# The end of an AdaLN block with attention and a mixture of experts: expert pairs one per shared step, kept split weights, last tiles stored one by one

## The chip, the cores and the metric

The kernel runs on one core of a Trainium2 chip. The metric is the device time of one execution in microseconds (us), the median of several runs. Five engines work side by side, each through its own list of instructions in order: TensorE (PE, matmuls; its weight loads are shown as PEld), VectorE (DVE), ScalarE (ACT), GpSimd (POOL) and SyncE (SP), which here only issues DMAs. They wait for one another through semaphores.

## What is computed

```python
def _L0_ffn_ref(...):
    E, K = (32, 4); F, FS = (352, 1408); CAP = 64
    probs = jax.nn.softmax(x @ Wr, axis=-1)
    topw, topi = jax.lax.top_k(probs, K)
    topw = topw / jnp.sum(topw, axis=-1, keepdims=True)
    shared = silu(x @ Wsg) * (x @ Wsu) @ Wsd
    shared = shared * jax.nn.sigmoid(x @ Wse)
    ...
    xe = jnp.zeros((E, CAP, h), x.dtype).at[sel, posc].add(x[tok] * valid[:, None])
    g = silu(jnp.einsum('ech,ehf->ecf', xe, Wg))
    u = jnp.einsum('ech,ehf->ecf', xe, Wu)
    ye = jnp.einsum('ecf,efh->ech', g * u, Wd)
    y_pair = ye[sel, posc] * (w * valid)[:, None]
    out = shared.at[tok].add(y_pair)
...
h = _layernorm(x, axis=-1) * (1 + ca) + sa
x = x + ga * _L0_attn_ref(h, ...)
h = _layernorm(x, axis=-1) * (1 + cb) + sb
x = x + gb * _L0_ffn_ref(h, ...)
```

x has 2 x 1024 tokens of 512 values. Each token goes to its 4 best of 32 experts, each of which takes at most 64 tokens in the order in which they come; a shared feed-forward network of hidden size 1408 serves all tokens.

## The kernel before

The attention (L483 and on) takes the first 670 us. All that the change touches, but for two lines at the end of the attention's SP program, is in `finish` (L1101 and on).

The 2048 tokens are 16 tiles of 128 (TT), in 8 router pairs of two tiles (PR) and 4 chunks of 4 tiles (CH, QC). The shared network's hidden size is cut in 11 columns of 128 (FT). A shared step n (0 to 43, NS) is one column for one chunk: `gate_up(n, 0)` (12 matmuls to `ps_gate`), `gate_up(n, 1)` (12 to `ps_up`) and, for the step before, `down(n - 1)` (12 to the four `ps_acc` banks, one per tile of the chunk). I call 12 such matmuls a block. There are three products for each because the f32 values are split in a high and a low part. The weights of a step, 768 KB, are loaded by SP to `w_raw` (two buffers), ACT makes the high part `w_h` of them (L1673) and DVE the low part `w_l` (L1878), both with three buffers; that is `split(n)`, which ACT and DVE do for step n+1 at the start of step n, ACT after `down(n - 2)`. DVE then makes `gu` (L2010) from `ps_up` and ACT's `sil`, ACT its high part `gu_h` (L1740), DVE its low part `gu_l` (L2014).

All engines walk through the same points g = 3n, 3n+1, 3n+2, the places behind the three blocks of step n on PE, and at each point do what is due there:

- the router pairs: projection of the attention's result, norm, router, top 4, slots of the tokens; POOL then sends the rows of h to the experts' memory `xe_d` (L1444, eight indirect DMAs per pair);
- the experts, two at a time (pair e, 0 to 15), in four stages at the points STARTS[e] to STARTS[e]+3: stage 0 transposes the tokens (L1571), stage 1 gate and up (L1580, 32 matmuls), stage 2 transposes the product (L1586), stage 3 down (L1594, 12 matmuls); ACT then copies the rows and SP stores them to `ye_d`. Gate and up weights (2816 KB) have two buffers, and SP issues pair e+2 once stage 1 of pair e is done; the down weights (1024 + 384 KB) have one, and SP issues pair e+1 once stage 3 of pair e is done;
- the combination of tile t in two halves (HALF_AT): POOL has gathered the tile's 4 expert rows per token (L1465, four indirect DMAs, buffers for four tiles), ACT makes the first weighted row (L1679), DVE adds two more in the first half, and in the second adds the last (L1885), multiplies by `gb` (L1897) and adds `rest` (L1901), which is the tile's residual plus shared part as stored in `res_d`; SP stores the result. For the last chunk DVE adds to `res` instead (L1904);
- `add_shared(c)` at point 33(c+1)+2: DVE multiplies each `ps_acc` bank of the chunk by its gates (L1915) and adds it to `res` (L1919). `down` of the new chunk's first step waits until all four banks are read.

At step 11(c+1)+1, ahead of the points of that step, SP runs `store_res(c)` and `load_res(c+1)`: it waits for add_shared, stores four `res` tiles, waits until they have landed, and loads the residuals of the next chunk. In step 34 it then issues the first two `rest` loads. SP issues nothing else while it waits. Before, STARTS runs from 40 to 94 with distances of 3 or 4 points (6 of the 15 are 3), the last stage 3 stands at point 97, and the halves of the tiles stand at points 102 to 131. After the last step `add_shared(3)` follows, and SP stores the four last tiles.

## Time and profile before

| | |
|---|---|
| median of 3 runs | 1313.67 us (1312.86 to 1315.15) |
| profiled execution, its own time | 1313.53 us |
| its span | 1311.8 us |
| mean granted clock of TensorE | 0.961 |

```profile
PE 1232.2 (94%) x6120; PEld 764.5 (58%) x6120; DVE 758.3 (58%) x1378; ACT 545.9 (42%) x925; POOL 529.9 (40%) x341
PE   4998999999999999999978999979999999995996
PEclk7995999999999999999988999989999999997998
DMA  6613223333233332224044673559879798927550
```

The first line gives each engine's busy time, its share of the span and the count of its instructions. The others cut the span into 40 slices of 32.8 us: the busy share of PE in tenths, the clock granted to it in tenths of full speed (2.4 GHz), and the mean busy share of the 16 DMA engines. The slices from the 27th to the 36th are the experts' stretch, the last four the tail.

### The profile page before, as it was taken

The numbers are of one execution on the slowest core, as the hardware profiler recorded it, in microseconds if no ns is written. First come the engines' busy times: TensorE is split into PE (matmuls) and PEld (weight loads), VectorE is DVE, ScalarE is ACT, GpSimd is POOL, SyncE is SP. The second block draws the span as 40 slices with busy tenths as digits, with TensorE's granted clock in tenths as the row PEclk, the third lists the DMA queues.
The fourth block names the chain that finished last, engine by engine and source line by source line (L and its number), as shares of the span: only waits on it lengthen the run. The fifth ranks groups of instructions, "written<-read, shape, count | busy, mean of one in ns | idle before, by whom it ended". The sixth has DMA issues, their size and how long they took to land. (4 is left out here: it accounts for less than half of the span.)

```text
span 1311.8 us, 17373 instructions
## 1 busy us (share of the span) xinstructions
PE 1232.2 (94%) x6120; PEld 764.5 (58%) x6120; DVE 758.3 (58%) x1378; ACT 545.9 (42%) x925; POOL 529.9 (40%) x341
## 2 busy tenths in 40 slices
PE   4998999999999999999978999979999999995996
PEld 2774555555555555554347888856566666664774
DVE  6627666666666666667847877752222422224987
ACT  2520555555555555556625545522222222221432
POOL 2131456666666666557720444450000000026771
PEclk7995999999999999999988999989999999997998
DMA  6613223333233332224044673559879798927550
GB/s 250 239 37 92 57 66 74 74 74 70 71 74 74 75 74 66 66 54 126 26 141 135 214 231 104 177 186 387 317 267 356 269 383 321 335 104 256 172 169 32
DMA packets 79470, 206.40 MB, mean 157 GB/s; under 512 B 22902, under 2 KB 31734, under 8 KB 74520
## 3 DMA queue, kind: packets, MB, share of 16 engines
q1 hardware_dynamic: 68760, 195.80, 45.1%
q0 software_dynamic: 10624, 9.50, 2.5%
q8 instruction: 49, 0.80, 0.3%
q14 instruction: 37, 0.30, 0.1%
HBM read 163.71 MB, written 41.16 MB: 156 GB/s over the span
## 5 line engine op out<-in xcount | busy, mean ns | idle before, releaser
L765 POOL TENSOR_TENSOR acc<-probs 128x1024 f32<-128x1024 f32 x126 | 298.6, 2391 | 189.0 <-PE ps_o L859 185.8
L975 DVE TENSOR_REDUCE mx<-ps_s 128x1 f32<-128x512 f32 x512 | 317.1, 683 | 89.1 <-PE ps_s L811 87.7
L950 ACT ACTIVATE probs<-ps_t 128x512 f32<-128x512 f32 x512 | 271.1, 599 | 143.6 <-PE ps_t L829 126.5
L811 PE MATMUL ps_s<-stack 96*128 96x512 f32 x512 | 220.6, 453 | 5.2 <-issue 3.9
L829 PE MATMUL ps_t<-stack 98*128 98x512 f32 x512 | 206.5, 414 | 3.1 <-ACT probs L950 3.1
L811 PEld LDWEIGHTS ps_s<-stack 96*128 96x128 f32 x512 | 98.1, 196 | 102.4 <-DVE mx L975 62.4
L829 PEld LDWEIGHTS ps_t<-stack 98*128 98x128 f32 x512 | 96.3, 190 | 69.8 <-ACT probs L950 41.3
L840 PE MATMUL ps_o<-probs,v_all 128*32 128x512 f32 x1024 | 136.4, 605 | 0.0
L1457 POOL MEMSET e_gu<- 128x4096 f32 x1 | 3.5, 3522 | 274.2 <-PE ps_b L1580 274.2
L1740 ACT ACTIVATE gu_h<-gu 128x512 fp32r<-128x512 f32 x44 | 27.8, 632 | 172.2 <-DVE gu L2010 172.2
L1444 POOL DMA_INDIRECT xe_d<-h,slot_i x64 | 73.3, 1145 | 58.9 <-DVE slot_i L1874 41.8
L1878 DVE TENSOR_TENSOR ws_l<-ws_raw,ws_h 128x1536 fp32r<-128x1536 f32 x44 | 77.1, 1752 | 31.8 <-ACT ws_h L1673 31.8
L1545 PE MATMUL ps_gate<-h2h,ws_h 128*128 128x512 f32 x176 | 74.7, 424 | 22.1 <-DVE ws_l L1878 20.0
L1465 POOL DMA_INDIRECT e_gu<-ye_d,slots x64 | 74.4, 1162 | 37.8 <-issue 19.5
L1925 DVE TENSOR_TENSOR e_h<-e_sil,ps_b 128x352 f32<-128x352 f32 x16 | 8.3, 521 | 140.1 <-ACT e_sil L1691 140.1
L1559 PE MATMUL ps_acc<-ws_h,gu_h 128*128 128x512 f32 x176 | 73.5, 418 | 4.9 <-DVE gu_l L2014 2.6
L1673 ACT ACTIVATE ws_h<-ws_raw 128x1536 fp32r<-128x1536 f32 x44 | 65.3, 1484 | 24.3 <-PE ps_acc L1559 13.4
L966 DVE TENSOR_TENSOR part<-ps_s,part 128x512 fp32r<-128x512 f32 x32 | 22.0, 692 | 89.4 <-ACT part L923 89.4
L1545 PE MATMUL ps_up<-h2h,ws_h 128*128 128x512 f32 x176 | 71.5, 406 | 0.0
L1545 PE MATMUL ps_gate<-h2h,ws_l 128*128 128x512 f32 x176 | 71.2, 405 | 0.0
L1545 PE MATMUL ps_gate<-h2l,ws_h 128*128 128x512 f32 x176 | 71.0, 403 | 0.0
L1559 PE MATMUL ps_acc<-ws_l,gu_h 128*128 128x512 f32 x176 | 70.9, 403 | 0.0
(243 smaller groups left out, 2039.8 us busy)
## 6 DMA issues: line engine op xcount, KB each, us to landing
e_gu<-in_wgu SPq DMA_DIRECT2D x16, 2816.0 KB, 10.3
ws_raw<-in_wsh SPq DMA_DIRECT2D x44, 768.0 KB, 7.1
stack<-part SPq DMA_DIRECT2D x184, 128.0 KB, 2.3
e_da<-in_wd_a SPq DMA_DIRECT2D x16, 1024.0 KB, 6.0
e_db<-in_wd_b SPq DMA_DIRECT2D x16, 384.0 KB, 7.7
x_sb<-in_x SPq DMA_DIRECT2D x16, 256.0 KB, 5.1
wm<-in_wmod SPq DMA_DIRECT2D x4, 1024.0 KB, 7.3
xe_d<-zero SPq DMA_DIRECT2D x16, 256.0 KB, 9.1
```

The lines of the kernel that those rows point to most:

```text
L765: eng.tensor_tensor(acc[:, hd, :], old, new, ALU.add).then_inc(s_add[hd], 1)
L811: eng.matmul(bank(what), stack[0:STACK, u % SLOTS3, hd, qt * P:(qt + 1) * P], stack[0:STACK, u % SLOTS3, 2 + hd, cc * HALF:(cc + 1) * HALF ...
L829: eng.matmul(ps_t[tile % BANKS][:], stack[:, u % SLOTS3, 2 + hd, kt * P:(kt + 1) * P], stack[:, u % SLOTS3, hd, cc * HALF:(cc + 1) * HALF] ...
L840: mm = eng.matmul(ps_o[HN * g:HN * (g + 1), 0, :], v_all[:, QT * (u // NI) + kt, head:head + HN], probs[:, (QT * u + kt) % RING, hd, cc * ...
L950: eng.activation(probs[:, (QT * u + kt) % RING, hd, cc * HALF:(cc + 1) * HALF], ps_t[tile % BANKS][:], ACT.Exp, scale=SCALE).then_inc(s_ex, 1)
L975: eng.tensor_reduce(mx[:, u % 2, at, cc:cc + 1], bank(("S", u, m)), AX.X, ALU.max)\
L1444: eng.indirect_dma_start(out=xe_d, out_offset=index, in_=h2[:, q, r], in_offset=None, bounds_check=SLOTS - 1, oob_is_err=False).then_inc(s ...
L1465: eng.indirect_dma_start(out=got[t % GOT][k], out_offset=None, in_=ye_d, in_offset=bass.IndirectOffsetOnAxis(ap=slots[:, t, k:k + 1], axis=0),
L1545: mm = eng.matmul(bank[:], w[:, n % 3, col:col + P], h[:, k, c * HALF:(c + 1) * HALF], start=(k == 0 and m == 0), stop=(k == KT - 1 and m ...
L1559: mm = eng.matmul(acc[q][:], g[:, n % 2, q * P:(q + 1) * P], w[:, n % 3, 2 * D:3 * D], start=(j == 0 and m == 0), stop=(j == FT - 1 and m ...
L1673: eng.activation(w_h[:, n % 3], w_raw[:, n % 2], ACT.Copy).then_inc(s_wh, 1)
L1878: eng.tensor_tensor(w_l[:, n % 3], w_raw[:, n % 2], w_h[:, n % 3].bitcast(F32), ALU.subtract).then_inc(s_ws, 1)
```

## The change

STARTS becomes 42 + 3e: one pair per shared step, from point 42 to 87, the last stage 3 at point 90. The first two `rest` loads go to point 92, and every `rest` load also waits until its chunk has been stored. The halves of the tiles stand at points 95 to 128. Routing of pair 6 comes at points 29 and 30 (before 31 and 33).

The columns of the odd chunks run backwards, so that the first three steps of a chunk use the same columns as the last three of the chunk before; their split weights stay in their buffers, and load and both splits are left out (steps 11 to 13, 22 to 24, 33 to 35). 35 loads remain of 44. A shared load is still issued two loads ahead.

At the very end PE signals each of the four `ps_acc` banks by itself; DVE makes the products of the four tiles in buffers of their own and the sums of tiles 1 and 3, POOL the sums of tiles 0 and 2, and SP stores each. DVE waits once for all combined tiles. At the end of the attention the two `ct` copies of unit 6 are issued ahead of the four stores of its context rather than after them.

```diff
@@ attention, SP @@
+            eng.wait_ge(s_cn, PAIRS - 1)
+            first_ct(PAIRS - 2)
             store_ctx(PAIRS - 2)
-            first_ct(PAIRS - 2)
             eng.wait_ge(s_cn, PAIRS)
@@ finish @@
-    STARTS = [40 + (54 * e) // 15 for e in range(E // 2)]
+    STARTS = [42 + PTS * e for e in range(E // 2)]
+    GATHER = STARTS[-1] + 5
-    HALF_AT = [LAST + 3 + (30 * h) // (2 * TT) for h in range(2 * TT)]
+    HALF_AT = [GATHER + 3 + (35 * h) // (2 * TT) for h in range(2 * TT)]
+    KEPT = 3
+    SLOT = []
+    for n in range(NS):
+        c, p = divmod(n, FT)
+        SLOT.append(n % KEPT if n < KEPT else SLOT[n - 1 - 2 * p] if p < KEPT and c else SLOT[n - KEPT])
+    LOADS = [n for n in range(NS) if n < FT or n % FT >= KEPT]
+    def column(n):
+        c, p = divmod(n, FT)
+        return p if c % 2 == 0 else FT - 1 - p
     def first_route_at(g):
-        return [PR - 1] if g == TAIL else [n for n in pairs_at(g, 12) if n < PR - 1]
+        return [PR - 1] if g == TAIL else [PR - 2] if g == TAIL - 5 else [n for n in pairs_at(g, 12) if n < PR - 2]
@@ SP @@
-            def load_shared(n):
-                ge(eng, s_ws, n - 1)
-                eng.dma_start(w_raw[:, n % 2], wsh[n % FT]).then_inc(s_wl[n % 2], 16)
+            def load_shared(i):
+                ge(eng, s_ws, i - 1)
+                eng.dma_start(w_raw[:, i % 2], wsh[column(LOADS[i])]).then_inc(s_wl[i % 2], 16)
             def load_rest(t):
                 ge(eng, s_tot, t - 1)
+                eng.wait_ge(s_rst, 16 * QC * (t // QC + 1))
...
+                if g == GATHER:
+                    eng.wait_ge(s_e1, E // 2 - 1)
+                    for t in range(2):
+                        load_rest(t)
...
-                if n + 2 < NS:
-                    load_shared(n + 2)
+                if n in LOADS and loads_to(n) + 1 < len(LOADS):
+                    load_shared(loads_to(n) + 1)
...
-                eng.wait_ge(s_res, QC * (CH - 1) + q + 1)
-                eng.wait_ge(s_tot, REST + q + 1)
+                if q % 2 == 0:
+                    eng.wait_ge(s_last, q // 2 + 1)
+                else:
+                    eng.wait_ge(s_res, REST + q // 2 + 1)
@@ POOL, at its end @@
+            for q in (0, 2):
+                eng.wait_ge(s_half, q + 1)
+                eng.tensor_tensor(res[:, q], res[:, q], last[q], ALU.add).then_inc(s_last, 1)
@@ ACT and DVE @@
             def split(n):
+                if n not in LOADS:
+                    return
...
+            def add_last_shared():
+                eng.wait_ge(s_tot, TT)
+                for q in range(QC):
+                    t = REST + q
+                    eng.wait_ge(s_dq, q + 1)
+                    eng.scalar_tensor_tensor(out=last[q], in0=acc[q][:], scalar=sgate[:, t:t + 1],
+                                             in1=gbt[:, t // (TT // B)], op0=ALU.mult, op1=ALU.mult)\
+                        .then_inc(s_half, 1)
+                    if q % 2 == 1:
+                        eng.wait_ge(s_half, q + 1)
+                        eng.tensor_tensor(res[:, q], res[:, q], last[q], ALU.add).then_inc(s_res, 1)
```

## Rows read from the trace of the kernel before

**Rows 1.** Busy us by stretch, with instructions; then PE clock, DMA share, GB/s.

```profile
888.60:1180.40 291.80, 291.80 (x1465) 182.07 (x1466) 81.64 (x113) 74.90 (x104) 7.05 (x2) 1.00 0.80 303
1185.70:1303.20 117.50, 94.86 (x385) 75.15 (x383) 90.83 (x119) 35.04 (x46) 70.29 (x62) 0.90 0.48 158
```

**Rows 2.** Waits of PE from 1188 on: releaser, total us, times, longest.

```profile
PE ps_gate L1545 <- DVE ws_l L1878: 20.0, 5, 15.1
```

**Rows 3.** Chain that ended last, tail: start us, us, what.

```profile
1174.67 2.73 PE ps_b L1594 x12
...
1183.10 2.72 PE ps_up L1545 x12
...
1195.99 6.02 DMA res_d<-res
...
1212.14 5.27 PE ps_gate L1545 x12
```

**Rows 4.** DVE by time, one tail step: start us, us, operation, idle before.

```profile
1230.49 0.68 DVE L2010 TENSOR_TENSOR gu<-sil,ps_up 128x512 f32<-128x512 f32 x1
...
1233.94 0.68 DVE L2014 TENSOR_TENSOR gu_l<-gu,gu_h 128x512 fp32r<-128x512 f32 x1
...
1236.66 1.57 DVE L1885 SCALAR_TENSOR_TENSOR part<-e_gu,wtop,part 128x512 f32<-128x512 f32 x2
...
1239.83 0.68 DVE L2010 TENSOR_TENSOR gu<-sil,ps_up 128x512 f32<-128x512 f32 x1
```

**Rows 5.** DVE by time, add_shared(2), its first and last instruction.

```profile
1188.58 0.75 DVE L1915 SCALAR_TENSOR_TENSOR part<-ps_acc,sgate,gbt 128x512 f32<-128x512 f32 x1 [0.59 <-PE ps_acc L1559]
...
1193.90 0.69 DVE L1919 TENSOR_TENSOR res<-res,part 128x512 f32<-128x512 f32 x1
```

**Rows 6.** POOL by time, the first gather.

```profile
1180.99 1.08 POOL L1465 DMA_INDIRECT e_gu<-ye_d,slots  x1 [8.74 <-DMA ye_d<-part]
```

**Rows 7.** Page, groups: count, busy us, mean ns, idle before, by releaser.

```profile
L1465 POOL DMA_INDIRECT e_gu<-ye_d,slots x64 | 74.4, 1162 | 37.8 <-issue 19.5
```

**Rows 8.** SP's issues by time: two chunk boundaries, and the last stores.

```profile
865.26 1.78 SPq L1315 DMA_DIRECT2D res_d<-res  x4
869.48 2.10 SPq L1323 DMA_DIRECT2D res<-x_d  x4
...
1031.15 2.31 SPq L1315 DMA_DIRECT2D res_d<-res  x4
1042.56 1.74 SPq L1323 DMA_DIRECT2D res<-x_d  x4
...
1304.74 4.87 SPq L1410 DMA_DIRECT2D out<-res  x4
```

**Rows 9.** DMAs issued in 1030:1050, and in 1205:1290: median us to landing.

```profile
e_db<-in_wd_b SPq DMA_DIRECT2D x1, 384.0 KB, 15.7
...
out<-part SPq DMA_DIRECT2D x12, 256.0 KB, 2.1
```

**Rows 10.** PE by time, the transposes of the first expert stage.

```profile
878.68 0.75 PE L1571 MATMUL ps_a<-ident,part 128*128 128x128 f32 x4 [3.97 <-DMA part<-xe_d]
```

**Rows 11.** Chain, the block behind these transposes.

```profile
879.42 4.26 PE ps_acc L1559 x12
```

**Rows 12.** POOL by time, a 128x512 product of two tiles.

```profile
663.26 1.30 POOL L771 TENSOR_TENSOR cnorm<-o_sb,rsum 128x512 f32<-128x512 f32 x1
```

**Rows 13.** Chain, stage 3 of three pairs, at distances of 3 and 4 points.

```profile
1024.72 2.73 PE ps_b L1594 x12
...
1041.68 2.73 PE ps_b L1594 x12
...
1061.50 2.73 PE ps_b L1594 x12
```

**Rows 14.** Page, DMA issues: KB each, median us to landing.

```profile
e_db<-in_wd_b SPq DMA_DIRECT2D x16, 384.0 KB, 7.7
```

**Rows 15.** Busy us, one stretch of the experts (columns as rows 1).

```profile
890.00:920.00 30.00, 30.00 (x148) 19.29 (x147) 7.86 (x11) 9.43 (x12) 0.00 (x0) 1.00 0.96 376
```

More of the change, by code:

```diff
@@ L1117, in finish, with loads_to @@
     ROWS = H2_ROWS
-    HALF_AT = [LAST + 3 + (30 * h) // (2 * TT) for h in range(2 * TT)]
+    HALF_AT = [GATHER + 3 + (35 * h) // (2 * TT) for h in range(2 * TT)]
     assert STARTS[-1] + 3 < LAST
+    KEPT = 3
[7 more added lines that the diff above has]
+        return p if c % 2 == 0 else FT - 1 - p
+    def loads_to(n):
+        return sum(1 for m in LOADS if m <= n)
     def pairs_at(g, t):
@@ L1126, in first_route_at @@
     def first_route_at(g):
-        return [PR - 1] if g == TAIL else [n for n in pairs_at(g, 12) if n < PR - 1]
+        return [PR - 1] if g == TAIL else [PR - 2] if g == TAIL - 5 else [n for n in pairs_at(g, 12) if n < PR - 2]
     def positions_at(g):
-        return [PR - 1] if g == TAIL + 1 else [n for n in pairs_at(g, 14) if n < PR - 1]
+        return [PR - 1] if g == TAIL + 1 else [PR - 2] if g == TAIL - 4 else [n for n in pairs_at(g, 14) if n < PR - 2]
     def stages_at(g):
@@ L1163, in finish @@
         total = [e_x, e_y]
+        last = [free[0][:, n * D:(n + 1) * D] for n in range(QC)]
         acc = [late[f"ps_acc{n}"] for n in range(QC)]
@@ L1223, in finish @@
         s_dn = sem("down_done")
+        s_dq = sem("last_down_tile_done")
+        s_half = sem("last_tiles_gated")
+        s_last = sem("last_rows_ready")
         s_xc = sem("x1_chunk_loaded")
@@ L1400, in _ @@
                     load_res(n // FT)
-                if n == NS - FT + 1:
-                    eng.wait_ge(s_e1, E // 2 - 1)
-                    for t in range(2):
-                        load_rest(t)
                 for part in range(PTS):
@@ L1533, in gate_up @@
                 c, j = n // FT, n % FT
-                eng.wait_ge(s_ws, n + 1)
+                eng.wait_ge(s_ws, loads_to(n))
                 if j == 0 and c == 0:
@@ L1544, in gate_up @@
                     for m, (w, h) in enumerate(((w_h, h2h), (w_l, h2h), (w_h, h2l))):
-                        mm = eng.matmul(bank[:], w[:, n % 3, col:col + P], h[:, k, c * HALF:(c + 1) * HALF],
+                        mm = eng.matmul(bank[:], w[:, SLOT[n], col:col + P], h[:, k, c * HALF:(c + 1) * HALF],
                                         start=(k == 0 and m == 0), stop=(k == KT - 1 and m == 2))
@@ L1558, in down @@
                     for m, (g, w) in enumerate(((gu_h, w_h), (gu_h, w_l), (gu_l, w_h))):
-                        mm = eng.matmul(acc[q][:], g[:, n % 2, q * P:(q + 1) * P], w[:, n % 3, 2 * D:3 * D],
+                        mm = eng.matmul(acc[q][:], g[:, n % 2, q * P:(q + 1) * P], w[:, SLOT[n], 2 * D:3 * D],
                                         start=(j == 0 and m == 0), stop=(j == FT - 1 and m == 2))
-                mm.then_inc(s_dn, 1)
+                    if n == NS - 1:
+                        mm.then_inc(s_dq, 1)
+                if n < NS - 1:
+                    mm.then_inc(s_dn, 1)
             def expert(e, stage):
@@ L1670, in split @@
             def split(n):
-                eng.wait_ge(s_wl[n % 2], 16 * (n // 2 + 1))
+                if n not in LOADS:
+                    return
+                i = LOADS.index(n)
+                eng.wait_ge(s_wl[i % 2], 16 * (i // 2 + 1))
                 ge(eng, s_dn, n - 2)
-                eng.activation(w_h[:, n % 3], w_raw[:, n % 2], ACT.Copy).then_inc(s_wh, 1)
+                eng.activation(w_h[:, SLOT[n]], w_raw[:, i % 2], ACT.Copy).then_inc(s_wh, 1)
             def first_row(t):
@@ L1876, in split @@
             def split(n):
-                eng.wait_ge(s_wh, n + 1)
-                eng.tensor_tensor(w_l[:, n % 3], w_raw[:, n % 2], w_h[:, n % 3].bitcast(F32),
+                if n not in LOADS:
+                    return
+                i = LOADS.index(n)
+                eng.wait_ge(s_wh, i + 1)
+                eng.tensor_tensor(w_l[:, SLOT[n]], w_raw[:, i % 2], w_h[:, SLOT[n]].bitcast(F32),
                                   ALU.subtract).then_inc(s_ws, 1)
@@ L1912, in add_shared @@
                     ge(eng, s_res, t)
-                    if c == CH - 1:
-                        eng.wait_ge(s_tot, t + 1)
                     eng.scalar_tensor_tensor(out=tmp, in0=acc[q][:], scalar=sgate[:, t:t + 1],
@@ L2016, in _ @@
                 point(PTS * n + 2)
-            add_shared(CH - 1)
+            add_last_shared()
 def kernel(L0_attn_query, L0_attn_key, L0_attn_value, L0_attn_Wqkv, L0_attn_Wproj, L0_attn_bproj,
```

## The prediction

> **What bounds the kernel now.** I read the busy times by stretch first. TensorE (PE) is at work for the whole of the expert stretch, 291.80 of 291.80 us, so nothing but its own work counts there; in the last stretch, 1185.7 to 1303.2, it is busy for 94.9 of 117.5 us at a clock of 0.90 [rows 1]. The change removes no matmul, so all that it can give back is idle time and slow clock. The list of waits says what PE waits for in the last stretch: the low half of the shared weights, a VectorE (DVE) instruction, 20.0 us in 5 waits, one of 15.1 us [rows 2]. The chain tells how that one came about: at the end of chunk 2 SP sends four `res` tiles to memory, waits 6.02 us for the last, loads four others, and only then issues the `rest` load on which DVE stands, in tile 0's last addition, with the next split behind it; when that split is there, the block of 12 matmuls takes 5.27 us where the same kind took 2.72 ahead of it: the lower of the clock's two levels [rows 3]. From there on DVE is the bound: the step shown lasts 9.34 us from one `gu` to the next [rows 4], and PE wants three blocks, 8.17 us. I call the end of up(33) U; it is 1185.7 before, and PE ends at U+117.5. The 32 blocks from U on are worth 87.2, so 30.3 us are lost. The profiled run has 1.73 us outside its span (1313.53 against 1311.80) and lies 0.14 under the median of the runs.
>
> **The tail, rebuilt.** DVE's pieces, from start to start [rows 4]: `gu_l` and a second half (b) take 2.72 (1233.94 to 1236.66), a first half (a) and a split 3.17; two L1885 operations last 1.57, nearly 1.5 to the next start, so a is 1.48, split 1.68, `gu` and `gu_l` 0.6 each, b 2.12. Where `a` stands right behind `gu` (point 3n+1) 1.4 come on top (3.45 from `gu` to `gu_l`), since ACT first makes `gu_h` and the first row. add_shared takes 6.05 (0.75 + 0.69 four times, with gaps), its last read of `ps_acc` is over after 5.3 [rows 5].
> The last expert stage moves from point 97 to 90, its end S to U-27.5. POOL's first gather follows it by 3.6 us (1180.99 against 1177.40, the end of the last `ps_b`) [rows 3, 6], and 64 gathers cost 74.4 + 19.5 us of issue, 1.47 each, 5.9 per tile [rows 7]. With 2.1 us for landing, as an output tile takes [rows 9], tile t is there by S+11.6+5.9t; ACT asks for it from S+12.6 on, and then every 2.19 points, 5.97 us. So the gathers lead, by 1 us at tile 0 and by more at the end, where DVE runs late, and they don't bind. The first `rest` loads, at point 92, no longer stand behind the chunk's stores.
> Steps 32 to U: no split is due (33 to 35 are kept), DVE keeps up. From U: gu 0.1, tile 2 b, gu_l, tile 3 a at 3.4, add_shared 4.9 to 10.95. Down(33), due at U+8.2, waits for the last read of `ps_acc`, to 10.3: a stall of 2.1, which I let be followed by one slow block of 4.3, as the block behind the 3.97 us wait is [rows 10, 11]. So up(35) ends at U+20.1. DVE: tile 3 b, gu(34) at 13.1, tile 4 a at 15.1, gu_l, b, tile 5 a at 19.3 plus a delay d, split(36) done and gu(35) at 22.4+d; PE wants that split at 22.9. (The coupling throughout: gate(n+1) starts when split(n+1) is done and down(n-1), one block behind up(n), has ended; gu(n) starts when up(n) has ended. DVE may therefore lag by one block for free.)
> The delay d is SP's: the output store of tile 3, whose buffer tile 5 needs, stands behind the chunk's stores. SP has their `res` at U+11. At the first boundary it took 4.2 us from the first store to the first load, then 2.1 for issuing the loads [rows 8]; so the output store goes at 17.3, lands 2.1 later [rows 9], and ACT's first row of tile 5 is ready at 20.2: d = 1. With the 7.4 us of the later boundary (three issues of 0.46 ahead of the 6.02) [rows 3] d is 4. The lighter one is nearer, since in the new order the first, full gathers are over by then; I take 1.5.
> On from gu(35), the stretches from `gu` to `gu` are 7.2, 8.6, 9.35, 8.6, 7.2, 9.35, 8.6 and, without a split, 6.1: gu(43) at 87.6+d. PE's limit is passed only at steps 37, 38, 40 and 41, by 0.2 to 0.6. Down(42) and down(43) end at about U+92.2+d, 93.7. Before it was 117.5: **23.8 gained**, 6.5 of the 30.3 stay lost.
>
> **The part ahead.** The first expert stage waited 3.97 us for tokens that POOL was still sending, and the block after its transposes took 4.26 in place of 2.72 [rows 10, 11]. Routing of pair 6 now comes 2 and 3 points earlier, the stage 2 blocks (5.5 us) later, and POOL ends some 4 us sooner: **5.5 gained**. Nothing is late behind it: gate and up weights of pair 0 are issued at point 28 as before. The stall of down(11) behind add_shared(0) stays.
> Stage 3 and the next stage 0 now meet at one point in all 15 cases, 6 before. Four points with the stages apart last 19.82, three with them together 16.96; the difference is 0.14 more than a block [rows 13]. Nine times: **1.2 gained**.
> The kept weights take away 9 loads, 9 ACT and 9 DVE splits. Six of the nine lie where PE is busy anyway and are worth nothing; three lie in steps 32 to 34 and are counted above. They cover add_shared and the tiles that now lie beside it; without them DVE, and so PE, would be 5 us later (3 x 1.68).
> First_ct ahead of store_ctx: six issues either way, and DVE waits for all of them: 0, between -0.3 and +0.3. The earlier waits on `res` stores are met by then.
>
> **The end.** Before, from 1303.2 DVE works 6.05, the last of the four stores is issued by 1309.6 (1304.74 + 4.87), and the span ends 2.2 later [rows 8], 8.6 in all. After: the first tile is ready 2 us before PE ends, DVE does four products and two sums, 4.55 us in sum, POOL two sums at 1.30 each (its 128x512 product) [rows 12]. Last sum at +2.65, store issued by +3.6, end at +5.8: **2.8 gained**. Rows show no POOL sum beside such a DVE sum, so I bound this part by 0 and 3.
> By the Trainium skill (SBUF — State Buffer, "Who interferes with whom") a DVE instruction with two SBUF inputs and a GpSimd one that reads SBUF shut each other out for their whole length; by that rule the end would come up to 1.3 us later, an estimate with POOL's 1.30. No row here shows the two together.
>
> **What it costs: the boundary at step 23.** Here the denser expert order meets SP's blocking. Before, SP sent `res` at 1031.15 and could not load until 1042.56; down weights issued at 1045.3, after both, needed 15.7 us, to 1061.0, and stage 3 began at 1061.50: half a microsecond to spare, at a distance of four points [rows 8, 9, 13]. Now it is three. Let T be the end of down(21). add_shared(1) ends at T+7.2, the stores land and the loads go from T+11.4 to T+13.5 (first boundary's times), the down weights are issued at 13.5 although they could go at 5.8; with the 7.7 us that they take in the median [rows 14] the last, issued at 13.9, lands at T+21.6, and stage 3 wants it at T+20.1. Price 1.5, from 0 to 5 (stores that land 2 us later, and a slow block). No shared weights are loaded there, which is why it isn't worse.
> Elsewhere in the pairs: 4.85 MB of expert data and 0.79 of shared weights per 16.96 us (the pitch of 3 points, 1024.72 to 1041.68 [rows 13]) are 333 GB/s. The trace has 376 GB/s over 30 us without one idle microsecond of PE [rows 15]. Hidden.
>
> **Sum.** 1313.53 - 23.8 - 5.5 - 1.2 - 2.8 + 1.5 = 1281.7; against the median of the runs, 0.14 higher, it is the same number to within what the rows can tell.
>
> **Rivals.** (1) *A denser tail.* DVE's load equals PE's time, within 1 us per step, so every late store or first row adds up; with d = 4 (2.5 more), a second slow block (1.6), 0.5 more at each of 6 steps (3) and half the gain at the end (1.4) it is 1290. For it: DVE bound nine steps in a row before. Against: the measured pieces leave PE waiting 0.2 to 0.6 a time. Chance 0.20.
> (2) *Slower: the expert stretch becomes bound by DMA.* Down weights have one buffer, free for 14.2 of 17 us. If the queue gave less than 333 GB/s over the stretch, every pair would wait; the 32 us are eaten at 2.1 us for each of 15 pairs, that is 5.64 MB in 19.1 us or 295 GB/s, the point from which the change costs time; at 280 a pair takes 20.1 us and the time is 1281.7 + 15 x 3.2 = 1329. For it: landing of 15.7 us. Against: a mean of 303 with PE never idle [rows 1], and 376 [rows 15]. Chance 0.04 for slower, 0.05 for a part (1290 to 1310).
> By the Trainium skill (SBUF — State Buffer, summary for kernel authors) HBM gives a core about 358 GB/s; the trace's 376 over 30 us is above it. By that rule rival 2 has room too, but the step with the boundary, 6.95 MB in 17 us, would be 2.4 us late.
> (3) *Not what it says:* the `rest` load's new place finds another blocker (its added wait for `res` stores, or SP held in an expert stage), and the 15.1 us come back with their slow block of 2.5: 1299, chance 0.03; with the splits worth nothing too, and each tail step as long as before, 1313, chance 0.02.
> (4) *Less lost than built:* nothing at step 23, d = 0, and the 1.4 of ACT gone in one step of five, where DVE comes late: 1281.7 - 1.5 - 1.5 - 1.4 = 1277. Chance 0.10. The forecast has the rest, 0.56, with 1278 to 1286.
>
> **Range and chances.** 1275 to 1292 leaves out rival 2, rival 3 and the outer parts of 1 and 4. A difference of 0.2% (2.6 us) is about what a measurement of this kernel can tell. Faster 0.94, same 0.02, slower 0.04.
>
> **What would show it.** The last expert stage ends near 1151, 27 us before up(33) at 1179; PE idle in the tail under 8 us, none of it for a `rest` load; PE's last matmul near 1273, 5.8 before the end of the span; the first expert stage without a wait. One wait of stage 3 or none near step 23. Wrong if PE waits for `e_da`/`e_db` in many pairs, if ACT waits for gathers, or if the DVE steps are longer than 9.4 us.

## The result, and the profile after

The changed kernel takes 1299.31 us in the median of 4 runs (1297.77 to 1300.07), the kernel before 1313.58 on the same chip (4 runs). The ratio is 0.9886 with a 95% interval of 0.9871 to 0.9901: faster by 1.1%. The forecast was 1281.7 with a range of 1275 to 1292. The direction was right; of 31.8 us forecast, 14.3 came.

The profiled run of the changed kernel took 1299.95 us with a span of 1298.2, where the sum leads to a span of 1280.0. So 18.2 us are to be found. The first view is the stretches (columns as in [rows 1]): the last 100 us of the experts, the time from their end to up(33)'s end, the tail in two pieces, and what lies behind PE's last matmul.

```profile
1060.00:1160.40 100.40, 100.40 (x516) 60.37 (x514) 25.13 (x36) 24.94 (x34) 7.04 (x2) 1.00 0.74 277
1160.40:1187.90 27.50, 27.50 (x121) 22.73 (x122) 14.46 (x19) 7.72 (x11) 19.03 (x17) 1.00 0.75 238
1187.90:1222.00 34.10, 26.24 (x102) 20.84 (x101) 24.09 (x35) 9.00 (x12) 24.00 (x22) 0.90 0.50 161
1222.00:1288.30 66.30, 65.39 (x283) 52.38 (x282) 58.56 (x76) 22.80 (x30) 32.19 (x28) 1.00 0.32 109
1288.30:1298.20 9.90, 0.00 (x0) 0.00 (x0) 3.22 (x4) 0.00 (x0) 1.42 (x2) 0.73 0.27 106
```

PE is without a gap where the experts run at the new distance; the tail loses its time in 34 us near its start, not throughout; and 9.9 us lie behind PE's end. PE's waits (releaser, total, times, longest) name the places. The last two rows are from the window of the tail alone, the others from the whole span.

```profile
PE ps_acc L1506 <- DVE ct_l L1781: 3.5, 1, 3.5
PE ps_b L1624 <- DMA e_db<-in_wd_b: 3.3, 1, 3.3
PE ps_a L1552 <- DVE mask L1867: 3.1, 2, 2.6
...
PE ps_gate L1572 <- DVE ws_l L1914: 6.0, 4, 5.1
PE ps_acc L1586 <- DVE part L1949: 2.8, 1, 2.8
```

The 15.1 us of [rows 2] are gone, and so is the wait of [rows 10]. New are a wait for the mask, one for the down weights, and 5.1 us for a split in the tail. The chain (start us, us, what) shows the slow blocks that stand behind each of them: 4.20, 4.17 and 5.49 us, where such blocks take 2.7 to 2.85.

```profile
842.90 4.20 PE ps_up L1572 x12
...
1039.36 3.03 DMA res_d<-res
1044.72 9.60 DMA e_db<-in_wd_b
1054.46 4.17 PE ps_b L1624 x12
...
1200.71 2.92 DMA res_d<-res
1205.20 5.81 issue
1215.03 5.49 PE ps_gate L1572 x12
```

To set all kernels side by side I cut each profiled run at four instructions: the start of the first gate block, the first matmul with the experts' up weights (`ps_b`, 2.4 us into stage 1), the last matmul with `e_da` in the last expert stage 3 (S', 1.4 us ahead of that stage's end), and the end of PE's last matmul. They are read from the rows of the PE tiles (min/median/max ns, first to last start); for the changed kernel:

```profile
L1572 PE MATMUL ps_gate<-h2h,ws_h x176: 387/389/792, 701.5 to 1279.2; 128*128 128x512 f32 x176
...
L1610 PE MATMUL ps_b<-e_gu,part x256: 459/459/459, 889.9 to 1151.2; 128*64 128x352 f32 x128
...
L1624 PE MATMUL ps_b<-e_da,e_ht x128: 592/592/1115, 898.4 to 1158.9; 128*64 128x512 f32 x128
...
L1586 PE MATMUL ps_acc<-ws_h,gu_l x176: 388/389/628, 726.0 to 1287.9; 128*128 128x512 f32 x176
```

| profiled run | first gate | to first expert | to S' | to PE's end | to span's end | span |
|---|---|---|---|---|---|---|
| before | 700.4 | 185.6 | 289.9 | 127.3 | 8.6 | 1311.8 |
| forecast | 700.4 | 185.6 | 265.5 | 122.7 | 5.8 | 1280.0 |
| after | 701.5 | 188.4 | 269.0 | 129.4 | 9.9 | 1298.2 |
| a_again | 700.4 | 188.5 | 266.1 | 129.4 | 9.9 | 1294.3 |
| e1_route_late | 700.1 | 184.6 | 265.7 | 129.9 | 9.9 | 1290.2 |
| e2_sums_dve | 700.5 | 188.2 | 265.5 | 129.7 | 6.2 | 1290.1 |
| e2b_one_sum | 699.3 | 188.6 | 270.5 | 128.0 | 7.3 | 1293.7 |
| e3_res_later | 701.7 | 188.8 | 264.3 | 122.5 | 9.9 | 1287.2 |
| e4_no_swap | 699.5 | 188.7 | 268.0 | 128.1 | 9.9 | 1294.2 |
| e5_all | 699.8 | 183.1 | 264.2 | 122.6 | 6.2 | 1275.9 |
| e6_no_kept | 700.6 | 202.8 | 268.7 | 131.4 | 9.9 | 1313.4 |
| e7_old_pitch | 701.4 | 186.2 | 289.9 | 120.2 | 9.3 | 1307.0 |
| e8_no_kept_later | 701.1 | 196.8 | 264.8 | 126.3 | 9.9 | 1298.9 |
| e9_before_later | 700.3 | 185.1 | 289.9 | 119.4 | 8.6 | 1303.3 |
| e10_all_tilewise | 700.7 | 183.0 | 264.2 | 123.6 | 6.2 | 1277.7 |

(The row "forecast" is the sum of the prediction cut the same way. Compare the columns "to first expert", "to S'" and "to PE's end" between kernels of one pitch only: with the old pitch, in before, e7 and e9, the first expert stage lies 2 points earlier in PE's order and S' 7 points later.) Against the forecast the changed kernel is late by 1.1, 2.8, 3.5, 6.7 and 4.1 us: the five places of the experiments below.

### The profile page after: what moved, and what is told of

Same layout as the page of the kernel before. It is cut to its first block and busy times, and to the rows that moved or that the text cites. A ratio compares the mean times of both kernels' runs of the same rounds, so it can differ in the third digit from the quotient of the medians.

```text
span 1298.2 us, 17340 instructions
## 1 busy us (share of the span) xinstructions
PE 1227.5 (95%) x6120; PEld 762.8 (59%) x6120; DVE 742.9 (57%) x1367; ACT 535.0 (41%) x916; POOL 530.6 (41%) x343
## 5 line engine op out<-in xcount | busy, mean ns | idle before, releaser
L2059 DVE TENSOR_TENSOR gu<-sil,ps_up 128x512 f32<-128x512 f32 x44 | 30.1, 685 | 130.0 <-PE ps_up L1572 107.0
L1914 DVE TENSOR_TENSOR ws_l<-ws_raw,ws_h 128x1536 fp32r<-128x1536 f32 x35 | 61.4, 1755 | 16.9 <-ACT ws_h L1706 16.9
L1572 PE MATMUL ps_up<-h2h,ws_l 128*128 128x512 f32 x176 | 69.3, 394 | 0.0
## 6 DMA issues: line engine op xcount, KB each, us to landing
stack<-part SPq DMA_DIRECT2D x184, 128.0 KB, 2.3
```

Of the source, the lines that this page charges most:

```text
L1572: mm = eng.matmul(bank[:], w[:, SLOT[n], col:col + P], h[:, k, c * HALF:(c + 1) * HALF], start=(k == 0 and m == 0), stop=(k == KT - 1 and ...
L1914: eng.tensor_tensor(w_l[:, SLOT[n]], w_raw[:, i % 2], w_h[:, SLOT[n]].bitcast(F32), ALU.subtract).then_inc(s_ws, 1)
```

## The experiments

The kernels below ran in four groups, each on a chip of its own and with the kernel before beside it: a_again to e3 (before: 1312.60), e2b and e4 to e6 (1312.29), e7 to e9 (1313.30), e10 (1313.30). Across groups the ratios compare. Edits are against the changed kernel.

**The changed kernel again.**

> The changed kernel once more, so that the three kernels beside it are compared with it on one chip. Expected: 1298 to 1300 us, 1.1% below the kernel before. It also tells how far two measurements of the same kernel lie apart, which is what a difference of 2 or 3 us has to be held against.

Measured: 1296.27 us (1294.18 to 1296.99), ratio 0.9867 (0.9851 to 0.9883). Same kernel, 3 us less than in the first comparison and 2 below the expected range. The profiled runs say where: 1.1 us ahead of the first gate block and 2.9 at step 23, where the down weights took 8.06 us to land instead of 9.60 and no slow block followed. That stall varies from one profiled run to the next. A difference of 2 to 3 us between medians is therefore read here only together with the place in the trace.

**Routing of pair 6 back at its old points (e1_route_late).**

```
-        return [PR - 1] if g == TAIL else [PR - 2] if g == TAIL - 5 else [n for n in pairs_at(g, 12) if n < PR - 2]
+        return [PR - 1] if g == TAIL else [n for n in pairs_at(g, 12) if n < PR - 1]
(and the same in positions_at)
```

> One part undone: pair 6 is routed at points 31 and 33 again, as in the kernel before, all else as in the changed kernel. Theory: the waits of PE for the mask (3.1 us in four waits' worst) and the slow up block behind them (4.20 us where 2.85 is normal) at 834 to 847 us come from this part alone, they cost 4.1, and 0.9 of mask wait at pair 7 comes back: 3.2 us faster than the changed kernel. Rival: the early routing is what took the wait at the first expert stage away, not the start two points later; then up to 5.5 comes back there and the kernel is 0 to 2.3 us slower than the changed one. The trace of the first expert stage (PE's wait before its transposes) tells the two apart.

Measured: 1291.96 us, ratio 0.9839 (0.9816 to 0.9862), 4.3 below the changed kernel (a_again, here and below). The intervals of the two ratios overlap, so the trace carries the reading: the stretch to the first expert is 184.6 against 188.5 us. Of the mask waits 0.6 is left, the up block at that place takes 2.78, and the first expert stage starts without a wait for tokens. Theory right, rival wrong: the later start of the experts takes the wait of [rows 10] away without the early routing.

What the early routing ran into is plain in DVE's order of work in the changed kernel (start us, us, operation):

```profile
834.70 1.40 DVE L1817 SCALAR_TENSOR_TENSOR h<-x,mv,cb_t 128x512 f32<-128x512 f32 x2
836.02 0.17 DVE L1885 TENSOR_TENSOR seen<-seen,mask 128x32 bf16<-128x32 bf16 x1
...
838.50 1.41 DVE L1825 SCALAR_TENSOR_TENSOR h<-h,rstd,sb_t 128x512 f32<-128x512 f32 x2
...
841.94 0.59 DVE L1867 TENSOR_REDUCE mask<-onehot 128x64 bf16<-128x256 f32 x1
```

At one step DVE has the second half of pair 5's routing (836.0 to 837.9), pair 7's two `h` halves and the first half of pair 6's routing (to 842.5). The next thing in PE's own list is to count pair 6's mask, so PE waits for the end of DVE's, though the up block behind it has all it needs.

**The last sums: none, one or two on GpSimd (e2_sums_dve, e2b_one_sum).** In e2_sums_dve DVE does all four:

```
-            for q in (0, 2):
-                eng.wait_ge(s_half, q + 1)
-                eng.tensor_tensor(res[:, q], res[:, q], last[q], ALU.add).then_inc(s_last, 1)
...
-                    if q % 2 == 1:
-                        eng.wait_ge(s_half, q + 1)
-                        eng.tensor_tensor(res[:, q], res[:, q], last[q], ALU.add).then_inc(s_res, 1)
+                    eng.wait_ge(s_half, q + 1)
+                    eng.tensor_tensor(res[:, q], res[:, q], last[q], ALU.add)\
+                        .then_inc(s_res if q % 2 else s_last, 1)
```

> The last sums of output tiles 0 and 2 run on DVE, each behind its product, and no longer on POOL; all else as in the changed kernel. Theory: in the changed kernel the stores landed 4.6 us before the span ended and nothing was under way, because the program's end waits for POOL, whose end comes 7.2 us behind its last instruction (1291.0 to 1298.2). Without work on POOL at the end the span ends where the last store lands: PE's end plus 5.3 to 6.5, so 3.4 to 4.6 us less than the changed kernel. DVE's four sums cost 0.69 each instead of 1.2, so DVE doesn't end later. Rival: the 4.6 us belong to whatever a kernel with four separate last stores does at its end, or to DVE; then PE's end to the span's end stays at 9 to 10 us and the time is the same within 1 us.

> Only output tile 0's last sum stays on POOL, that of tile 2 is on DVE with the others. Graded test of the program's end: in four traces the span ended 7.2 us after POOL's last sum. POOL's sum of tile 0 ends 0.1 us behind PE's end (2.6 us ahead of tile 2's). Theory: the span ends 7.2 us behind that, so PE's end to the span's end is 7.3 us, against 9.9 with two sums on POOL and 6.2 with none; 2.6 us below the changed kernel. Rival: the 9.9 were DVE's slower sums or the stores, whose end is 1.0 to 1.5 us earlier here: then 8.4 to 8.9.

Measured: 1293.49 us, ratio 0.9855 (0.9834 to 0.9876), and 1294.83, ratio 0.9858 (0.9840 to 0.9877). The medians show less than was expected: 2.8 us below the changed kernel instead of 3.4 to 4.6, and by the ratios 1.2 instead of 2.6. Both differences are of the size of the scatter, and in e2b's profiled run the stall at step 23 was 4.4 us longer than in a_again. So the column "to span's end" decides: 9.9 with two sums on POOL, 7.3 with one (expected 7.3), 6.2 with none (expected 5.3 to 6.5). The last instructions of the two extremes (start us, us), first the changed kernel (span 1298.2):

```profile
1287.77 1.23 DVE L1968 TENSOR_TENSOR res<-res,e_gu 128x512 f32<-128x512 f32 x1
1288.93 1.40 DVE L1963 SCALAR_TENSOR_TENSOR e_gu<-ps_acc,sgate,gbt 128x512 f32<-128x512 f32 x2
1290.36 1.20 DVE L1968 TENSOR_TENSOR res<-res,e_gu 128x512 f32<-128x512 f32 x1
...
1287.17 1.29 POOL L1495 TENSOR_TENSOR res<-res,e_gu 128x512 f32<-128x512 f32 x1 [23.22 <-DVE e_gu L1963]
1289.75 1.26 POOL L1495 TENSOR_TENSOR res<-res,e_gu 128x512 f32<-128x512 f32 x1 [1.29 <-DVE e_gu L1963]
...
1288.48 3.43 SPq L1434 DMA_DIRECT2D out<-res  x4
```

then all sums on DVE (span 1290.1):

```profile
1286.09 0.74 DVE L1960 SCALAR_TENSOR_TENSOR e_gu<-ps_acc,sgate,gbt 128x512 f32<-128x512 f32 x1
1286.87 0.69 DVE L1964 TENSOR_TENSOR res<-res,e_gu 128x512 f32<-128x512 f32 x1
...
1283.43 4.49 SPq L1434 DMA_DIRECT2D out<-res  x4
```

In the first, the last store is issued by 1291.9 and an output store lands in 2.1; still the span goes on to 1298.2, 7.2 us behind POOL's last instruction (1291.01). In e1, e3 and a_again it is 7.2 too, in e2b (POOL's sum ends at 1286.57, span 1293.7) 7.1. In the second, the span ends 2.2 behind the last store's issue, as in the kernel before [rows 8]. If POOL needs 7.2 us in the kernel before too, which no trace shows, they lie in the shadow: its last instruction there is a gather that starts at 1283.4.

Those rows settle a second point. DVE's sum takes 1.20 to 1.23 us beside a POOL sum and 0.69 without. The prediction cited the Trainium skill (SBUF — State Buffer, "Who interferes with whom") for two such instructions shutting each other out; the trace agrees: DVE's sum ends 0.54 and 0.55 us behind POOL's, whose own sums take 1.29 and 1.26, no longer than the product of [rows 12]. It cost 0.5 us per sum and changed little, since POOL's end, not DVE's, is what the span waits for.

**Residual rows loaded three steps behind the stores (e3_res_later).**

```
                 if n % FT == 1 and n > FT:
                     store_res(n // FT - 1)
+                if n % FT == 4 and n > FT:
                     load_res(n // FT)
```

> The loads of the next residual tiles are issued three steps later than the stores of the old ones (step 4 of a chunk instead of step 1), so that SP no longer sits on the stores' landing with the expert's loads behind it; all else as in the changed kernel. Theory: the stall of PE at step 23 (3.3 us of waits for the expert's down weights, block of 4.17 us where 2.73 is normal) goes, and in the tail the store of tile 3 is issued some 3 to 4 us earlier, so that the wait and slow gate block at 1211 to 1220 us (some 6 us) shrink: 3.3 to 9 us faster than the changed kernel in all. First rival: the expert's weights come late because of the traffic of 16 row loads and stores themselves, wherever SP stands: no change at step 23, and the loads moved to step 26 only carry the stall there. Second rival, for the tail: what delays tile 5 is the gathers' pace and not the store, then the gate block keeps its wait and the gain is 3 us at most.

Measured: 1288.94 us (1287.05 to 1289.54), ratio 0.9809 (0.9795 to 0.9822): 7.3 below the changed kernel. PE has no wait for down weights at step 23 (264.3 against 266.1 in its fellow, 269.0 in the first trace), and the tail is 6.9 shorter. SP's issues at the two places, changed kernel first:

```profile
1038.03 1.79 SPq L1337 DMA_DIRECT2D res_d<-res  x4
1042.41 1.79 SPq L1345 DMA_DIRECT2D res<-x_d  x4
1044.25 0.43 SPq L1322 DMA_DIRECT2D e_da<-in_wd_a  x1
1044.72 0.44 SPq L1323 DMA_DIRECT2D e_db<-in_wd_b  x1
...
1199.38 1.79 SPq L1337 DMA_DIRECT2D res_d<-res  x4
1203.65 1.74 SPq L1345 DMA_DIRECT2D res<-x_d  x4
1205.44 0.43 SPq L1417 DMA_DIRECT2D out<-part  x1
```

and with the later loads:

```profile
1038.61 1.78 SPq L1337 DMA_DIRECT2D res_d<-res  x4
1040.44 0.56 SPq L1322 DMA_DIRECT2D e_da<-in_wd_a  x1
1041.05 0.65 SPq L1323 DMA_DIRECT2D e_db<-in_wd_b  x1
...
1194.64 3.25 SPq L1337 DMA_DIRECT2D res_d<-res  x4
1197.93 0.47 SPq L1417 DMA_DIRECT2D out<-part  x1
```

The first down weights go 1.8 us behind the first store instead of 6.2, the output store 3.3 instead of 6.1. The longest wait for a split in the tail falls from 5.1 to 0.8 us, and the 5.49 us block with it. The rivals are out: nothing stalls at step 26, and the gathers' pace did not hold the tail. The edit takes away two things at once, SP's hold and the burst of loads just ahead. In the tail the output store goes 3.3 us earlier after U (the end of up(33)) and lands in 3.6 us instead of 5.5. At step 23 the last down weights still take 8.4 us to land, so there it is the earlier issue that helps.

**The old order of the attention's last pieces (e4_no_swap).**

```
-            eng.wait_ge(s_cn, PAIRS - 1)
-            first_ct(PAIRS - 2)
             store_ctx(PAIRS - 2)
+            first_ct(PAIRS - 2)
```

> One part undone: the two pieces of the attention's last context go out in the old order (all stores of pair PAIRS-2 ahead of the direct copies). Theory: the swap puts the copies in front of the stores without anybody needing them earlier, and what the first projection block waits for lands last either way; undone it gives back 0.5 us (the low part's start on DVE 0.5 later than in the kernel before in the changed kernel's trace), range -1.2 to 0. Rival, the swap's own aim: the first projection block waits for these copies, and undone it starts 0.5 to 1 us later. PE's idle time ahead of the first projection blocks (3.5 and 4.0 us of waits in the changed kernel) tells.

Measured: 1298.51 us (1295.78 to 1299.21), ratio 0.9885 (0.9868 to 0.9902). The sign of the medians is against the theory, by less than this kernel's runs scatter. The trace is clearer than the time: PE's wait for the first low part (`ct_l`) is 3.0 us here, as in the kernel before, and 3.5 in every profiled kernel with the swap (9 of them), 3.0 in every one without (5).

```profile
PE ps_acc L1505 <- DVE ct_l L1780: 3.0, 1, 3.0
```

The swap costs 0.5 us there and its rival is wrong. The higher time isn't from this edit: the column to S' shows 268.0, once more the varying stall at step 23.

**No kept weights (e6_no_kept), and the same with later loads (e8_no_kept_later).**

```
-    LOADS = [n for n in range(NS) if n < FT or n % FT >= KEPT]
+    LOADS = list(range(NS))
...
-        SLOT.append(n % KEPT if n < KEPT else SLOT[n - 1 - 2 * p] if p < KEPT and c else SLOT[n - KEPT])
+        SLOT.append(n % KEPT)
```

> One part undone: no split weights are kept at a change of chunk, so 44 blocks are loaded and split instead of 35, all else as in the changed kernel (the columns still turn round at each chunk). Theory: the kept weights take their effect at the starts of the chunks alone: nine loads of 768 KB and nine splits come back around steps 11, 22 and 33; at step 22 and 33 they stand in front of or beside the residual rows and expert weights, so the stall at step 23 (1.8 us) becomes 5 to 8 and the tail's start grows by the split's 1.5 us on ACT and 1.3 on DVE for three steps: 4 to 10 us slower than the changed kernel. Rival: both engines and queues have the room, the loads come two steps ahead, and nothing that the kept weights save was on the path: same within 1.5 us.

> No kept weights (44 loads and splits), with the residual loads three steps behind the stores. Without kept weights alone the kernel took 1312.4 us, and PE waited 11.6 us for ACT in the first expert stage, where a load of shared weights took 16.9 us to land. Theory: that load stands behind 4.2 MB of expert loads which can't start before the tokens are routed, whenever SP has got rid of the residual rows; the wait of some 11 us stays, and only what the later loads gave on its own is gained (7 to 9 us): 1303 to 1306. Rival: the load was late since SP sat on the stores' landing with all loads behind it, so kept weights only repaired what SP's order did; then the wait goes and the time is 1289 to 1294.

Measured: 1312.43 us, ratio 0.9989 (0.9976 to 1.0001), so the whole gain of the change is gone; and 1302.13, ratio 0.9915 (0.9901 to 0.9929). The first is 16.2 above the changed kernel, more than the theory allowed, and not where it put most of it. In the profiled run, which is 2.7 above its median, 14.3 us are lost ahead of the first expert (202.8 against 188.5), 2.6 at step 23, 2.0 in the tail. The chain without kept weights shows the load that is late:

```profile
879.29 16.93 DMA ws_raw<-in_wsh
```

PE's waits show what it costs:

```profile
PE ps_a L1610 <- ACT part L1718: 11.6, 1, 11.6
```

And SP's issues, by time, what stands in front of it:

```profile
877.43 0.32 SPq L1314 DMA_DIRECT2D part<-xe_d  x1
...
878.74 0.51 SPq L1318 DMA_DIRECT2D e_gu<-in_wgu  x1
879.29 1.93 SPq L1310 DMA_DIRECT2D ws_raw<-in_wsh  x2
```

A 768 KB load took 17 us to land; 4.5 MB of expert loads had been issued in the 2 us ahead of it. In the changed kernel the load at that place takes 15.2 us as well, but nothing waits for it. Here ACT stood on it for its split, and the expert's first copy, which is behind the split in ACT's order, held PE for 11.6 us. By the Trainium skill (DMA: Bandwidth & Descriptors, "Queues, rings and completion order") each DMA engine takes what SP issues in the order of issue; the trace agrees, with that load's 17 us against a median of 6.2 for the 35 loads of the changed kernel. With later residual loads the wait is 7.5 and not 11.6: mostly the order of the loads (theory), partly SP's hold (rival), and the time fell 1 us below the theory's range. With SP free kept weights are worth 13.2 us (1302.13 against 1288.94).

**The old places of the experts (e7_old_pitch).**

```
-    STARTS = [42 + PTS * e for e in range(E // 2)]
+    STARTS = [40 + (54 * e) // 15 for e in range(E // 2)]
...
-    HALF_AT = [GATHER + 3 + (35 * h) // (2 * TT) for h in range(2 * TT)]
+    HALF_AT = [GATHER + 3 + (30 * h) // (2 * TT) for h in range(2 * TT)]
```

> One part undone: the experts start at the old places (40, 43, 47, 50, ... 94, so 54 points for 15 steps instead of 45) and the tail's gathers and combines follow from place 99 and in 30 points instead of 35; kept weights and all else as in the changed kernel. Theory of the prediction: the tail's gain hangs on the pitch, since the gathers start when the last expert stage has ended; here that stage ends 7 places later, which are 20 us of PE's work that lie ahead of the gathers again, the tail has 12 to 20 us more idle time, and the time is 1308 to 1316 us. Rival: the unused traffic that the kept weights take away is what made the tail short; then the old places give at most 5 us more than the changed kernel, 1296 to 1301.

Measured: 1308.37 us, ratio 0.9963 (0.9949 to 0.9977). Theory right: the rest of the change without the new pitch gives 0.4%. Neither half carries the gain alone, as the pitch without kept weights (e6) gives 0.1%; together they give 1.1 to 1.3%. PE's wait for splits in the tail is 13.1 us with one of 9.3, and the first expert stage waits 2.8 for its tokens again.

**Control: the kernel before, with the later loads (e9_before_later).** Its edit is that of e3.

> The kernel before with one edit: the residual loads three steps behind the stores. Control for whether SP's sitting on the stores' landing cost anything before the change. Theory: in the kernel before the experts' loads had 54 points for 15 steps and slack for it, PE had no wait for the expert's down weights at step 23, and in the tail the first tiles waited for the last expert stage anyway; 0 to 3 us faster, 1309 to 1313. Rival: SP's hold was a cost of its own in both kernels (SP stood 9 us between the store of the second chunk's rows and the load of the next), and 6 to 8 us go as they did in the changed kernel: 1304 to 1306.

Measured: 1307.21 us, ratio 0.9958 (0.9945 to 0.9971), 6.1 us below the kernel before. My theory (0 to 3) is wrong and the rival nearer. The gain is nearly all in the tail, 127.3 to 119.4 in the profiled run (which is 2 us below its median), where the longest wait for a split falls from 15.1 [rows 2] to 9.4. The later loads help the old kernel too: SP's hold had a cost there, which I had read only as the lateness of the `rest` load.

**Four edits together (e5_all)**: e1, e2, e3 and e4.

> Four edits of the changed kernel together: pair 6 routed at points 31 and 33, all last sums on DVE, the residual loads three steps behind the stores, and the last two pieces of the attention's context in their old order. Theory: the terms lie at different places and add up: 3.2 to 4.3 us (route, as the run alone gave), 3.7 (end), 8.5 (loads: 1.8 at step 23 and 6.9 in the tail, read from the run's trace against the unchanged one), 0.5 (order): 1280 us, 2.5% below the kernel before, about the 1281.7 that was forecast for the changed kernel. Rival: the tail is bound by the gathers, which start when the last expert stage has ended whatever the rest does; what the route edit gains ahead of it is kept, but the tail's gain of the loads edit is partly the same time as another's: 1284 to 1287 us.

Measured: 1278.15 us (1277.62 to 1281.58), ratio 0.9741 (0.9723 to 0.9758). The terms add up as the theory said, and better by 2. Some of that may be luck: in the profiled run the block behind the wait at step 11 took 2.97 us by the chain, where e1, with a wait of 2.2 as here, had 4.50. It is 1.3% below the changed kernel by the ratios, 2.6% below the kernel before, and no kernel of this study is clearly faster.

**And PE released tile by tile (e10_all_tilewise)**, on top of the four:

```
-                if j == 0:
-                    ge(eng, s_tmp, QC * c)
                 for q in range(QC):
+                    if j == 0 and c > 0:
+                        eng.wait_ge(s_tmp, QC * (c - 1) + q + 1)
```

> The version with the four edits together, and one more: at a change of chunk PE waits for the release of each of the four accumulators ahead of its own three matmuls, not for all four ahead of the first. In the version with four edits PE waited 2.7 and 2.2 us for DVE there (blocks 11 and 33), and the block behind the wait at step 11 took 4.58 us instead of 2.72. Theory: DVE releases an accumulator every 1.51 us and PE needs 0.7 for one, so PE follows DVE and ends each of the two blocks 0.7 us behind DVE's last release; the wait and the slow block were 4.1 us at step 11 and 2.7 in the tail, of which 0.7 remain each: 5 us faster than the version with four edits, 1272 to 1274. Rival: the short stops between the four parts make PE's clock fall all the same, or what comes next (the split of the weights on ACT and DVE) was late anyway: 0 to 2 us.

Measured: 1279.51 us (1276.71 to 1280.52), ratio 0.9737 (0.9722 to 0.9751): the same as without. The edit did what it was built for, but less was to be had than I expected: I had counted 4.58 us for the block at step 11, and in the profiled run of e5_all it is 2.97. Block 11 now goes on up to its fourth tile and stops for 0.2 us (PE, start us, us):

```profile
863.69 0.39 PE L1583 MATMUL ps_acc<-ws_h,gu_l 128*128 128x512 f32 x1
864.14 0.50 PE L1583 MATMUL ps_acc<-ws_h,gu_h 128*128 128x512 f32 x1
```

Counted from the first gate block, PE is 2.4 us ahead of e5_all when the block is done. But the stretch to the first expert is 183.0 against 183.1. The time came back as a wait for tokens, and in the tail (123.6 against 122.6) as a longer wait for a split, 2.2 for 0.9, with a block of 4.3 us for 2.9 behind it:

```profile
PE ps_gate L1569 <- DVE ws_l L1911: 3.2, 4, 2.2
...
PE ps_a L1598 <- DMA part<-xe_d: 2.0, 1, 2.0
```

The chain ahead of the first expert stage runs through POOL's scatters (`xe_d`, the last one at 872.97), which don't start earlier because PE does. Both my theory (5 us) and the rival's reason (the clock) were wrong; its number, 0 to 2, holds for what I had named second: what comes next was late anyway.

## Why the prediction was off, point by point

1. **What bounds the kernel.** Right: PE is without a gap between the experts but for step 23, and the time is given back at the waits. The 15.1 us wait went.

2. **The tail: forecast U+93.7, measured 100.45 (U at 1187.85, end at 1288.3); the step that failed is the delay d.** Nearly every date of that paragraph holds: first gather 3.6 us behind S (1163.99), add_shared at U+5.5 (4.9), stores at U+11.5 (11), 4.3 from stores to loads (4.2), the output store at U+17.6 (17.3). Then it took 5.5 us to land where I had put 2.1, the median of [rows 9]: it was issued right behind four residual loads. (ACT's wait for it is the 5.81 us of "issue" in the chain above.) ACT's first row was ready at U+23.9 instead of 20.2 and `gu`(35) came at U+27.0, so d was 4.6 and not 1.5, past even the bound of 4. PE waited 5.1 us for the split of gate(36), and the wait dragged a slow block along (5.49 for 2.72, 2.8 us), which the text had only in rival 1. The longer delay (3.1) and the slow block (2.8) make 5.9 of the 6.7 us. The other stall went the other way: behind add_shared(2) PE waited 2.8 us with no slow block after it (2.84), where the text had 2.1 and a block of 4.3. With SP free (e3) the tail is U+93.6, within 0.1 of the forecast, but in part by luck: `gu`(35) came at U+22.3 there, so d was 0, the sum for that is 92.2, and the rest took 1.4 longer than laid out.

3. **The boundary at step 23: forecast 1.5 with bounds 0 and 5.** The seven kernels with new pitch and unchanged loads show 1.3 to 6.3 over the 264.2 of the undisturbed ones, 4.8 in the trace of the first comparison. The mechanism is right (SP's hold, the down weights issued late; e3 removes it). The term was mis-sized, since I gave the down weights the 7.7 us of the median [rows 14]; right behind eight row transfers they took 9.6 in the first comparison (7.4 to 9.6 in the seven), and the slow block (4.17 for 2.73) was again left to the bound.

4. **Routing of pair 6: counted as a gain only, the plain mistake of the text.** It named POOL's earlier end and said that nothing was late behind it. It didn't ask what DVE has at points 29 and 30, although DVE's routing work is queued ahead of PE's counting. That cost 3.9 us (e1), and the gain it was to help with comes without it.

5. **First expert stage, 5.5 gained, and stage 3 with stage 0, 1.2:** right. The undisturbed stretch to S' is 264.2, forecast 264.0 without the boundary.

6. **Kept weights, "six of the nine ... are worth nothing": wrong in its reason, not in the sum.** I priced the nine loads by the busy time they take from engines. They are worth 16 us in this order (e6), 14 of them in the stretch to the first expert, because without them a load of shared weights that is needed at once stands in the queue behind the experts' first 4.5 MB. The sum had no stall there, so its total wasn't touched. Of the 5 us that the text gave to the three loads in the tail, 2.0 showed (e6 against a_again), 3.8 with SP free (e8 against e3).

7. **First_ct ahead of store_ctx:** forecast 0 within 0.3, measured a 0.5 us longer wait. The rest of the 1.1 us at the first gate block is scatter: a_again has 700.4.

8. **The end: forecast 2.8 gained, measured 1.3 lost (9.9 for 8.6).** The work was dated well (last sum at PE's end + 3.3, with 2.65 forecast; the contention's 0.5 us for each of DVE's two sums covers the difference). The step that failed is "the span ends 2.2 behind the last store's issue": a rule from a kernel in which POOL had long been idle. Moving POOL's last instruction behind PE's end made POOL's own end the last thing. The bounds, 0 and 3, left the other side of zero out for no reason shown by a row.

9. **The rivals.** The DMA-bound stretch is refuted: 100.4 of 100.4 us busy with 277 GB/s, and no pair waited outside step 23. Rival 1, the denser tail, named the right causes (a large d, a second slow block, less at the end) and gave 1290; it lacked the routing stall and POOL's end, without which the first trace would be at about 1292. Step 23 and the tail were each inside the bounds or near them, on the same side, since both hang on SP's hold; I had added them as if they were independent.

The sum with measured terms: 1.1 + 2.8 + 3.5 + 6.7 + 4.1 = 18.2 us. The dates under "what would show it" (1151, 1179, 1273) were also 1 to 2 us ahead of the text's own sum, which gives 1153.0, 1180.5 and 1274.2.

## What to carry to other kernels

A queue engine that waits for a store to land in order to reload the buffer holds everything issued behind it: put some steps between the two, and let no urgent transfer be issued just behind a burst (7.3 us in the changed kernel, 6.1 in the kernel before). When you move a step to an earlier place, list what each engine already has in that place, the one with the longest list first. Price a late arrival by what is in the queue ahead of it at that moment, not by the median landing, and add the slow block that may follow a stall; and before you hand another engine the last piece of work, look at how long the program takes to end behind that engine.

## What the runs showed of the hardware that I had not expected

- The span ends 7.1 to 7.2 us behind the last instruction of POOL (six traces: after, a_again, e1, e2b, e3, e7) when that is the last one, and 2.2 behind the issue of the last store when POOL is idle before.
- A 768 KB load took 17 us when 4.5 MB had been issued in the 2 us ahead of it; a 256 KB store took 5.5 behind four 256 KB loads, against 2.1 in the median.
- PE's clock in the slow blocks was the lower of its two levels (1.2 of 2.4 GHz): the granted clock is 0.50 in 1054 to 1056 us, behind a wait of 3.3 us. But not after every wait: in three other runs a wait of 1.2 to 1.8 us at the same place was followed by a block of 2.80 us, in e4 one of 2.0 us by a block of 4.49. Nor does the wait's length decide it: behind add_shared(2) PE waited 2.27 us in e4 and 2.28 in e1, and the blocks after it took 4.41 and 2.83.
- Of two sums with two SBUF inputs each, the one on DVE, started second, takes 1.2 us instead of 0.69 beside the one on POOL, which keeps its 1.26 to 1.29. DVE's product out of PSUM stays at 0.70 to 0.75 beside POOL's sum.
